# Down products two blocks behind the up products in a sequence layer with a mixture of experts

## What was changed

Four things are changed. The down products of a block run two blocks behind its up products instead of one, with a third hT buffer and a seventh buffer of gathered tokens; the w2 gathers, the row gathers, the finish of a block and the adding to the output move by one block with them. The first load of w2's four chunks, of which two were issued at the end of the first part and two behind the first two token gathers, is issued as a whole behind the first three token gathers. The fourth chunk of w1 is issued two steps earlier. For the own tiles from number 10 on (of 0 to 15), the root of the states' variance is computed on VectorE instead of GpSimd.

```diff
+VR = 10
-NXR = 6
+NXR = 7
-    hT = [... for i in range(2)]
+    hT = [... for i in range(3)]
 # GpSimd, first part
-                if 0 <= t - 21 < NV:
+                if 0 <= t - 21 < VR:
                     root_of_states(t - 21)
-                if t == NU + 3:
+                if t == NU + 1:
                     q.wait_ge(dimm, 16 * NT)
                     q.dma_start(w1b[:]...).then_inc(w1q, 16)
-                    first_w2(0)
-                    first_w2(1)
 # GpSimd, second part
             def next_w2(i, c):
-                if 1 <= i < NB:
-                    q.wait_ge(w2m, NCH * (i - 1) + c + 1)
-                    gather_w(w2sb[:, c * CH:(c + 1) * CH], w2t, w2l[c], i, c)
+                if 2 <= i <= NB:
+                    q.wait_ge(w2m, NCH * (i - 2) + c + 1)
+                    gather_w(w2sb[:, c * CH:(c + 1) * CH], w2t, w2l[c], i - 1, c)
             gather_x(0)
             gather_x(1)
-            first_w2(2)
-            first_w2(3)
             gather_x(2)
+            for i in range(4):
+                first_w2(i)
             for j in range(3, NID):
                 gather_ids(j)
-            for i in range(NB + 2):
+            for i in range(NB + 3):
...
-                        if i >= 2:
-                            add_out(i - 2)
-                        if 1 <= i <= NB:
-                            gather_rows(i - 1)
+                        if i >= 3:
+                            add_out(i - 3)
+                        if 2 <= i <= NB + 1:
+                            gather_rows(i - 2)
 # TensorE: down() reads hT[j % 3]
-            for i in range(NB + 1):
+            for i in range(NB + 2):
                 for c in range(NCH):
                     if i < NB:
                         up(i, c)
-                    if i > 0:
-                        down(i - 1, c)
+                    if i >= 2:
+                        down(i - 2, c)
                     if c == 2 and i + 1 < NB:
                         transpose_block(i + 1)
 # ScalarE: GELU writes hT[i % 3]
-                if i >= 2:
-                    s.wait_ge(w2m, NCH * (i - 1))
+                if i >= 3:
+                    s.wait_ge(w2m, NCH * (i - 2))
 # VectorE
+            def root_of_states(v):
+                y = rs2[:]
+                after()
+                ends(v_.tensor_scalar(v_h[:], mv_s[v % 2][:, 1:2], EPS1, 0.5, ALU.add, ALU.mult))
+                after()
+                ends(v_.tensor_scalar(y.bitcast(I32), v_h[:].bitcast(I32), -0.5, SEED, ALU.mult, ALU.add))
+                for i in range(3):
+                    after()
+                    ends(v_.scalar_tensor_tensor(v_t[:], y, v_h[:], y, ALU.mult, ALU.mult))
+                    after()
+                    ends(v_.scalar_tensor_tensor(y if i < 2 else rss[v % 2][:], v_t[:], 1.5, y,
+                                                 ALU.subtract, ALU.mult))
-                v_.wait_ge(rsd, v + 1)
+                if v < VR:
+                    v_.wait_ge(rsd, v + 1)
                     moments_of_states(step - 21)
+                    if step - 21 >= VR:
+                        root_of_states(step - 21)
-                if i >= 2:
-                    finish(i - 2)
+                if i >= 3:
+                    finish(i - 3)
```

More of the change, by code:

```diff
@@ L231, in build_nc @@
     w2sb = sb("w2sb", [128, NCH * CH], BF16, ffn)
-    hT = [sb(f"hT_{i}", [128, 32 * BLK], BF16, ffn) for i in range(2)]
+    hT = [sb(f"hT_{i}", [128, 32 * BLK], BF16, ffn) for i in range(3)]
     oh = sb("oh", [128, NB * E], F32, ffn)
@@ L628, in down @@
                         at = kk * D + dh * 512
-                        ins = t.matmul(bank(4 + 2 * (j % 2) + dh), hT[j % 2][:, kk * BLK:(kk + 1) * BLK],
+                        ins = t.matmul(bank(4 + 2 * (j % 2) + dh), hT[j % 3][:, kk * BLK:(kk + 1) * BLK],
                                        w2sb[:, at:at + 512], start=(kk == 0), stop=(kk == 31))
@@ L754, in _ @@
                 s.wait_ge(b1s, i + 1)
-                if i >= 2:
-                    s.wait_ge(w2m, NCH * (i - 1))
+                if i >= 3:
+                    s.wait_ge(w2m, NCH * (i - 2))
                 for m in range(32):
                     s.wait_ge(w1m, 32 * i + m + 1)
-                    s.activation(hT[i % 2][:, m * BLK:(m + 1) * BLK], up_psum(32 * i + m), AF.Gelu,
+                    s.activation(hT[i % 3][:, m * BLK:(m + 1) * BLK], up_psum(32 * i + m), AF.Gelu,
                                  bias=b1c[i % 2][:, m:m + 1]).then_inc(gel, 1)
```

## The computation

```python
# x: [4, 4096, 1024]; layer 0, then layer 1
n = layernorm(x)
decays = sigmoid(n @ Wd + bd); inj = n @ Wi + bi
states = scan(h = decays_t * h + inj_t)            # along the 4096 tokens
x = x + (layernorm(states, gamma, beta) + n)
n = layernorm(x)                                   # [16384, 1024]
logits = n @ router_w                              # 8 experts, top 2, softmax of the two
h   = gelu(n @ w1[e] + b1[e])                      # 1024 -> 4096
res = n + (h @ w2[e] + b2[e])                      # 4096 -> 1024
y   = sum over the two experts of gate * layernorm(res, gamma[e], beta[e])
x = x + y
```

## Where the time went without the edit

| | |
|---|---|
| time, median of 3 runs | 1921.82 us |
| profiled execution: its own time | 1912.17 us |
| profiled execution: span of its slowest core (core 5) | 1910.6 us |
| spans of the eight cores | 1786.5 to 1910.6 us |
| TensorE matmul busy | 1498.7 us, 78% |
| VectorE, ScalarE, GpSimd busy | 661.8, 641.2, 687.9 us |
| GpSimd's DMA queue | 65440 packets, 190.61 MB, 57.0% of the 16 DMA engines' span |
| mean granted TensorE clock, core 5 | 0.912 |

### Its profile

The page is one execution under the profiler, slowest core; times in us unless marked ns, Lnnn a source line. Parts: engine busy times, 40 slices in busy tenths (PEclk is TensorE's granted clock), DMA queues, the critical chain, the costliest instruction groups (busy, mean ns, idle before and its releaser), DMA issues.

```text
span 1910.6 us, 39239 instructions; the slowest of 8 cores (1786.5 to 1910.6 us)
## 1 busy us (share of the span) xinstructions
PE 1498.7 (78%) x14488; PEld 1005.3 (53%) x14488; DVE 661.8 (35%) x1355; ACT 641.2 (34%) x1524; POOL 687.9 (36%) x885
## 2 busy tenths in 40 slices
PE   3799887312799879769977987898799779879993
PEld 1344443212566656546654664666466557546671
DVE  2565777651042233223222422422232233224323
ACT  2566564321233323222322332333233223323330
POOL 1000367663244334333423442443244334324331
PEclk9899988556899999989989998999899989989997
DMA  9672555577315985992499399359916985991111
GB/s 221 153 148 85 140 136 146 145 153 137 86 24 86 167 196 80 170 168 56 72 169 190 85 177 169 71 105 169 176 24 101 170 179 101 173 179 25 23 24 22
DMA packets 79113, 234.03 MB, mean 122 GB/s; under 512 B 47120, under 2 KB 47888, under 8 KB 69712
## 3 DMA queue, kind: packets, MB, share of 16 engines
q0 software_dynamic: 65440, 190.61, 57.0%
q1 hardware_dynamic: 12480, 39.72, 6.6%
q10 hardware_dynamic: 1008, 1.19, 0.2%
HBM read 1415.26 MB, written 35.13 MB: 759 GB/s over the span
## 4 chain that ended last, share of the span: by engine, by line
PE 50%; DMA 33%; POOL 6%; issue 5%; DVE 4%; ACT 1%; another core or an unknown queue 0%; POOLq 0%; DVEq 0%; SPq 0%; ACTq 0%
PE pall L612 21%; PE pall L629 19%; DMA w2sb<-w2t,idxw 16%; DMA w1b<-w1t,idxw 9%; PE pall L507 8%; DMA w1a<-w1t,idxw 4%; DMA x<-ssm_x 2%; POOL p_t L323 2%; DMA ids_scr<-tg,slot 1%; ACT hT L759 1%; POOL p_y L322 1%; DVE xp L852 1%; POOL ids_scr L357 1%; DVE bst L778 1%; PE pall L591 1%
## 5 line engine op out<-in xcount | busy, mean ns | idle before, releaser
L759 ACT ACTIVATE hT<-pall,b1c 128x128 bf16<-128x128 f32 x1248 | 431.3, 367 | 1005.3 <-PE pall L612 952.9
L629 PE MATMUL pall<-w2sb,hT 128*128 128x512 bf16 x2496 | 600.8, 397 | 95.4 <-DMA w2sb<-w2t,idxw 95.0
L612 PE MATMUL pall<-xT,w1a 128*128 128x128 bf16 x7488 | 473.1, 223 | 87.7 <-ACT hT L759 51.7
L612 PEld LDWEIGHTS pall<-xT,w1a 128*128 128x128 bf16 x7488 | 443.7, 100 | 135.3 <-issue 109.5
L629 PEld LDWEIGHTS pall<-w2sb,hT 128*128 128x128 bf16 x2496 | 246.4, 102 | 386.7 <-issue 149.6
L438 POOL DMA_INDIRECT w2sb<-w2t,idxw x152 | 159.1, 1047 | 337.7 <-PE pall L629 319.2
L507 PE MATMUL pall<-xnT,wdi_b 128*128 128x512 bf16 x1024 | 242.3, 396 | 1.4 <-ACT xnT L669 1.4
L1020 DVE TENSOR_TENSOR tb<-pall,rowc 128x1024 f32<-128x1024 f32 x39 | 47.7, 1224 | 529.8 <-DMA rowc<-rowt,idxrow 369.1
L438 POOL DMA_INDIRECT w1a<-w1t,idxw x114 | 117.6, 1031 | 250.6 <-PE pall L612 241.2
L1015 DVE COPY xT<-pall 128x1024 bf16<-128x1024 bf16 x39 | 27.0, 691 | 450.4 <-PE pall L591 414.7
L612 PE MATMUL pall<-xT,w1b 128*128 128x128 bf16 x2496 | 157.3, 223 | 30.8 <-DMA w1b<-w1t,idxw 22.3
(11 more groups left out here) (133 smaller groups left out, 1004.7 us busy)
## 6 DMA issues: line engine op xcount, KB each, us to landing
x<-ssm_x SPq DMA_DIRECT2D x32, 512.0 KB, 5.9
xp<-ssm_x SPq DMA_DIRECT2D x16, 512.0 KB, 7.0
xp<-bet_r POOLq DMA_DIRECT2D x16, 512.0 KB, 5.7
out<-xp SPq DMA_DIRECT2D x16, 512.0 KB, 5.8
w2sb<-w2t POOLq DMA_DIRECT2D x4, 2048.0 KB, 31.3
w1a<-w1t POOLq DMA_DIRECT2D x3, 2048.0 KB, 18.6
wdi_b<-WdWi POOLq DMA_DIRECT2D x8, 512.0 KB, 21.9
xn_scr<-xr SPq DMA_DIRECT2D x16, 256.0 KB, 7.3
```

What stands on the lines that cost most here:

```text
L612: ins = t.matmul(up_psum(i), w[:, at:at + 128], xT[j % 2][:, kk * BLK:(kk + 1) * BLK], start=(kk == 0), stop=(kk == FC - 1))
L629: ins = t.matmul(bank(4 + 2 * (j % 2) + dh), hT[j % 2][:, kk * BLK:(kk + 1) * BLK], w2sb[:, at:at + 512], start=(kk == 0), stop=(kk == 31))
L759: s.activation(hT[i % 2][:, m * BLK:(m + 1) * BLK], up_psum(32 * i + m), AF.Gelu, bias=b1c[i % 2][:, m:m + 1]).then_inc(gel, 1)
```

## A guess before measuring

TensorE was taken as the bound, about 1260 us for 39 blocks, plus weight waits at changes of expert, where eight chunks share one queue. 1922 - 65 (w2 waits) - 10 (clock) + 6 (start) + 3 (end) gave 1856 us, between 1812 and 1902.

## Timing with the edit

Change in run time: -3.9%.

| | before | after |
|---|---|---|
| median of the executions | 1923.65 us (10, 1893.0 to 1972.42) | 1841.02 us (10, 1819.91 to 1945.29) |
| ratio of undisturbed executions, 95% interval | | 0.9607 [0.9536, 0.9679] |
| profiled execution, core 5 | 1910.6 us | 1830.3 us |

The kernel is faster by about 4%. In the profiled execution after the change (1893.8 us, span 1892.2 us) cores 6 and 7 were held up (1876.6 and 1892.2 us, where undisturbed executions show 1798.8 to 1836.0); core 5 was not, and as core 5 is also the core of the rows of before, it is read on both sides.

The account below looks back on a forecast made before the run.

Parts of the forecast that it names:

- w2's waits: TensorE's waits for w2 over the seven changes of expert: from about 100 us to about 35, minus 65 us.
- w1's waits: TensorE's waits for w1 at the changes of expert, 37.4 us after 700 us: they stay.
- The clock: TensorE's clock in the feed-forward part: some 10 us that the stalls now cost is regained.
- The start: Start of the feed-forward part, with its first w2 load and late roots moved: loses about 6 us.
- The two opposite terms: Start of the feed-forward part: index scatter no longer waits, minus 17 us; second block's w1 gather behind four chunks, plus 28.
- The end: End of the kernel: one more block of down products alone, no more products in all, plus 3 us.
- The strongest case for a slower kernel: Changes of expert: queue limits, w2 waits move to w1, start loses 28 us; about 1965 us, chance of slower 0.07.
- One premise of the forecast: Feed-forward part: TensorE does one block in 32.4 us where nothing holds it, so 39 blocks need about 1260 us.

## Looking back

### Why the prediction was right

The forecast was 1856 us, from 1812 to 1902; the kernel took 1841. The forecast took the loads at the changes of expert for what held TensorE up, and expected the second set's waits to fall where it is loaded a block later; that is what happened. The main cause of the gain: w2's four chunks used to stand right behind w1's four in GpSimd's queue at each change of expert, and with the down products two blocks behind they are issued a block later, so that each set is loaded while TensorE has work. TensorE's waits for w2 fell from 95.0 to 33.7 us on the core that was read on both sides, core 5, and the four blocks at each of the seven changes took 10.0 to 17.5 us less there. With the lag of two blocks alone the kernel took 0.9663 [0.9596, 0.9729] of its time before, with the start alone (all of w2's first load behind the token gathers, w1's fourth chunk earlier, the late roots on VectorE) 0.9975 [0.9899, 1.0051], with all of it 0.9607 [0.9536, 0.9679]. Three runs bear the mechanism out: with no weights moved, the lag gave nothing (1767.72 us with the down products one block behind, 1777.74 with two), and with w1 kept still the waits for w2 fell with one block as well, to 62.3 us on core 5, where a kernel with one block and all weights moved had 107.2. What is left there shows that w1's place ahead of w2 wasn't the whole of it: the short time between a chunk's coming free and its use counts too.

Point by point, on core 5, whose span went from 1910.6 to 1830.3 us (minus 80.3):

- **w2's waits, forecast to fall from about 100 us to 35.** From 95.0 to 33.7: minus 61. Right in cause, and in size on this core; over the eight cores the fall was 24 to 63 us, and with the lag alone 47.0 us were left on core 5.
- **w1's waits, forecast to stay.** After 500 us they went from 43.8 to 31.9 us: minus 12, which the forecast had left out.
- **The clock, forecast to give back 10 us.** Between the second block's up products and the last's, matmul busy time fell from 1170.6 to 1137.9 us. One block of down products (four times 3.45 us) lies outside that stretch now; the other 19 us are the same matmuls in less time, at a mean granted clock of 0.96 instead of 0.95, and 0.92 instead of 0.84 in the second change's load of w2. The term was half of what was measured.
- **The start, forecast to lose 6 us.** The second block's up products began at 493.36 instead of 491.69 us: a loss of 1.7. The two opposite terms were seen: the first tokens came 22 us earlier, and the next gather of w1, with all indices out of bounds, landed after 43.16 instead of 20.11 us, with four chunks of w2 issued right ahead of it instead of two. The Trainium skill's page "DMA: Bandwidth & Descriptors", section "SWDGE vs HWDGE vs iDMA", says that only one queue is allocated for the DMAs that GpSimd issues; a gather without data that waits 43.16 us agrees with it.
- **The end, forecast to cost 3 us.** From the last up products to the end it took 65.5 instead of 47.9 us; 13.8 of that are the block of down products that moved there. The rest, 3.8 us, is the cost. Its size was right, its path not quite: the forecast spoke of down products that run alone, but after the last up products the chain goes through the finish of each block and the gather of its rows, and one more finish stands on it (17.9 us from one to the next, 1768.53 to 1786.43).

The sum of the forecast was minus 66 us, of the terms as measured minus 80: the 14 us between are w1's waits (minus 12), the clock (minus 9) and the start (minus 4), against w2's waits (plus 4), the end (plus 1) and some 6 us left over (after 500 us the waits for GELU grew from 51.7 to 56.1 us, those with no releaser in the profile from 0.8 to 6.1).

The strongest case for a slower kernel, that the queue's throughput limits each change and the waits only move from w2 to w1, didn't come: w1's waits fell too. The queue isn't full over the whole of a block series: before, a full stretch of 117 us was followed by one with a DMA share of 0.23. The load's own rate lies in one range: in full stretches of core 5, 160 to 179 GB/s were written before (179 in the change between 605 and 694 us) and 172 to 188 after (188 between 595 and 640 us). The weights come in float32 and land in bf16, so the reads are at most twice that, 320 to 376 GB/s, an estimate that counts the other transfers of these stretches as if they were weights. The Trainium skill's "HBM Reference", "Specifications (TRN2)", gives about 358 GB/s as a core's share; this upper bound lies around it, and no run here shows what holds the load.

One premise of the forecast was wrong without harm: 32.4 us a block was taken as TensorE's pace "where nothing holds it". With no weights moved, the cores of one die do a block in 28.55 us without a stop, and those of the other stop for GELU (72.9 us in 90 stops on one core). On core 5 these waits differ by only 4.4 us before and after (51.7 and 56.1 us after 500 us), so they nearly drop out of the difference.

Open: the whole change and the lag alone lie 0.006 apart, within their intervals, so a small gain of both parts together isn't excluded. The lag was not run with w1 kept still, so how the rest of w2's waits divides between its own window and w1 isn't known. The late roots weren't run by themselves; the start as a whole was worth nothing that could be measured. What makes one die wait for GELU wasn't looked for.

### What to carry to other kernels

Where two sets of weights go through one queue, it counts not only how much they move but also when each is freed and needed: here, shifting the second consumer by one stage separated the loads, for one more buffer of the intermediate and one of the tokens, and gave about half of what moving no weights at all gave (0.9663 and 0.9316 of the time before). A gather that moves nothing still waits for the loads ahead of it in its queue (43.16 us here), so bringing work forward in front of a bulk load gains only as far as no later small transfer is needed before that load has landed. A changed order at the start is best priced at the first point that both kernels must reach in the same state, here the second block's up products, and not at the first instruction that comes earlier.

### What was not expected of the hardware

With no weights moved, the eight cores run the same instructions, yet those of die 1 took 1619.8 to 1623.5 us and those of die 0 1722.2 to 1763.7. A core of each, core 5 and then core 3, in the chain of waits (the transpose comes once a block):

```profile
914.34 0.45 PE pall L593 x8
914.78 3.57 PE pall L614 x64
...
942.89 0.45 PE pall L593 x8
```

```profile
916.73 0.45 PE pall L593 x8
917.18 2.23 PE pall L614 x40
919.41 0.09 issue
919.51 1.50 PE pall L614 x24
...
948.66 0.45 PE pall L593 x8
```

On core 5 the 64 up products of a quarter run through in 3.57 us and a block takes 28.55 us; on core 3 they break up, a block takes 31.93 us, and TensorE waits 72.9 us for GELU between 500 and 1800 us, where core 5 waits not once. A GELU instruction takes the same on both (367 and 369 ns). The waits aren't all of the difference: the granted clock was 1.00 on core 5 between 500 and 1600 us and 0.97 on core 3 between 500 and 1800 us, and for nearly the same number of matmuls (12441 and 12464) TensorE was busy 1091.6 us on the first and 1148.7 on the second. It was die 1 in the profiles before and after, and die 0 in all six profiles of the experiments; in each of the eight the slowest core is on the die that waits. A gain for which the other die's cores are read may be one that the time doesn't show.
